# Linear attention: four low-part subtractions per group of heads move from GpSimd to VectorE

### Which function is being tuned?

```python
def _L1_attn_ref(hidden_states, qkv_w, out_w, gate_w, norm_w):   # 32 heads of 128
    qkv = silu(hidden_states @ qkv_w.T)
    q, k, v = ...                                   # per head
    ...
    # block by block, equal to a decayed causal product:
    scores = einsum('bhnd,bhmd->bhnm', cq, ck) * diag_decay
    intra = einsum('bhnm,bhmd->bhnd', scores, cv)
    inter = einsum('bhnd,bhde->bhne', cq * q_decay, kv)
    ...
    xf = attn * rsqrt(mean(attn * attn, axis=-1) + EPS)
    normed = norm_w * xf
    gate = sigmoid(hidden_states @ gate_w.T)
    return gate * normed @ out_w.T
```

### What was edited?

For all groups but the first, POOL no longer makes the low parts of k, v, q and g; DVE makes them, at the place of the W step in its own walk through the plan. Before it subtracts, DVE waits for ACT's high part, and for the matmuls of the previous group that read the old low part. Nothing else moves; for the first group POOL still makes them.

```diff
@@ c_vector, in the W step
                                                      in1=cw(m, 0)[:, i, :].bitcast(F32), op0=ALU.mult,
                                                      op1=ALU.subtract).then_inc(cw_ready[m], 1)
+                    elif g:
+                        made, n = {"k": ("k_made", PAIR_HEADS), "v": ("v_made", 2)}.get(m, ("qg_made", 1))
+                        dve.wait_ge(cw_high[m], g + 1)
+                        dve.wait_ge(c[made], n * g)
+                        less(dve, cw_lo_all[:, flat[m]], c_stage_all[:, flat[m]], cw_hi_all[:, flat[m]]
+                             ).then_inc(cw_ready[m], 1)
                     continue
@@ c_gpsimd
-                if step[0] == "W" and step[1] != "o":
+                if step[0] == "W" and step[1] != "o" and step[2] == 0:
                     m, g = step[1:]
```

### Where does the old version spend its time?

One profiled execution on the slowest core, in us unless ns is written; L12 is line 12 of the kernel. 1 busy time (PEld: TensorE's weight loads), 2 busy tenths in 40 slices (PEclk: granted clock), 3 DMA queues, 4 the chain that ended last, 5 costly groups with the idle time before them and its releaser, 6 DMA issues.

```text
span 1705.9 us, 28233 instructions; the slowest of 8 cores (1611.4 to 1705.9 us)
## 1 busy us (share of the span) xinstructions
PE 1561.9 (92%) x10556; PEld 1428.2 (84%) x10556; DVE 1206.0 (71%) x2212; ACT 1071.8 (63%) x1701; POOL 909.9 (53%) x774
## 2 busy tenths in 40 slices
PE   6899999999889998989898999989897999999987
PEld 5787888887889898889898989889895888888885
DVE  4677767676667777777776777777776477776766
ACT  3554454455666666776766666766764677767765
POOL 2455555555566667666666666666502345555520
PEclk9999999999999999999999999999998999999988
DMA  5122222211322222222222222222220544454543
GB/s 138 21 52 71 71 67 65 51 17 28 100 53 63 55 53 65 53 54 64 53 61 57 53 53 65 53 63 54 52 87 7 179 149 148 149 149 149 154 155 107
DMA packets 102216, 133.80 MB, mean 78 GB/s; under 512 B 27104, under 2 KB 70112, under 8 KB 102080
## 3 DMA queue, kind: packets, MB, share of 16 engines
q1 hardware_dynamic: 79552, 129.12, 24.2%
q0 software_dynamic: 22528, 2.86, 6.0%
HBM read 131.31 MB, written 0.62 MB: 77 GB/s over the span
## 4 chain that ended last, share of the span: by engine, by line
PE 75%; DVE 11%; ACT 7%; issue 5%; another core or an unknown queue 1%; DMA 1%; SPq 0%; ACTq 0%; DVEq 0%
PE banks L1065 36%; PE bank L462 6%; PE bank L464 6%; PE bank L463 6%; PE banks L462 5%; PE banks L463 5%; PE banks L464 5%; DVE plain_b L1255 2%; PE banks L715 2%; DVE plain_c L1646 2%; DVE banks L1241 1%; PE bank L1423 1%; DVE plain_c L1643 1%; PE bank L1093 1%; ACT L1541 1%
## 5 line engine op out<-in xcount | busy, mean ns | idle before, releaser
L1022 POOL DMA_INDIRECT a_rows<-in_codebook_dram,codes_at x576 | 603.9, 1048 | 412.6 <-PE bank L464 149.7
L1065 PE MATMUL banks<-rounded_b 128*128 128x256 f32 x5568 | 704.7, 286 | 3.9 <-ACT rounded_b L1164 3.0
L1065 PEld LDWEIGHTS banks<-rounded_b 128*128 128x128 f32 x5568 | 687.6, 193 | 10.8 <-issue 4.9
L1241 DVE COPY_PREDICATED banks<-plain_b,banks 128x512 f32<-128x512 int32 x348 | 242.4, 697 | 199.6 <-PE banks L1065 153.6
L1174 ACT ACTIVATE plain_b<-banks 128x512 f32<-128x512 f32 x348 | 208.2, 598 | 232.1 <-DVE banks L1241 136.0
L468 POOL TENSOR_TENSOR rounded_cl<-plain_cw,rounded_cw 128x1024 fp32r<-128x1024 f32 x64 | 164.5, 2590 | 248.9 <-ACT rounded_cw L1411 248.9
L1255 DVE COPY_PREDICATED plain_b<-plain_b 128x1024 f32<-128x1024 int32 (+3 forms) x352 | 249.6, 709 | 1.7
L1164 ACT ACTIVATE rounded_b<-fp_b,one 128x1024 fp32r<-128x1024 f16 x174 | 198.9, 1143 | 0.1
L1156 ACT ACTIVATE fp_b<-fp_b,less_row 128x1024 f16<-128x1024 f16 x174 | 198.4, 1140 | 0.0
L1022 POOL DMA_INDIRECT early_b<-in_codebook_dram,codes_at x128 | 140.8, 1100 | 68.9 <-PE banks L1065 38.4
L1230 DVE TENSOR_SCALAR rounded_b<-fp_b,row_number 128x1024 fp32r<-128x1024 f16 x174 | 131.7, 757 | 1.4 <-PE bank L464 1.4
(11 more groups left out here) (202 smaller groups left out, 2971.4 us busy)
## 6 DMA issues: line engine op xcount, KB each, us to landing
fp_b<-code_rows_dram SPq DMA_DIRECT2D x87, 512.0 KB
a_rows<-in_codebook_dram,codes_at POOLq DMA_INDIRECT x576
plain_a<-in_w_q_dram SPq DMA_DIRECT2D x8, 1024.0 KB
plain_a<-in_w_o_dram SPq DMA_DIRECT2D x8, 1024.0 KB
plain_cw<-in_l_k_dram SPq DMA_DIRECT2D x16, 512.0 KB, 6.0
plain_cw<-in_l_v_dram SPq DMA_DIRECT2D x16, 512.0 KB, 4.2
plain_cw<-in_l_q_dram SPq DMA_DIRECT2D x16, 512.0 KB, 4.3
plain_cw<-in_l_g_dram SPq DMA_DIRECT2D x16, 512.0 KB, 4.1
```

Of the source, the lines that this page charges most:

```text
L1022: pool.indirect_dma_start(fetched(t)[0:m, at:at + CODE], None, codebook, bass.IndirectOffsetOnAxis(ap=codes_at[0:m, t, c:c + 1], axis=0)). ...
L1065: op = pe.matmul(candidates(n)[:, strip, :], row_hot[:, m % HOT_RING, blk, at:at + P], part[:, blk, :], start=blk == 0 and i == 0, stop=bl ...
L1241: dve.copy_predicated(candidates(n)[:, :, 0:half], mask[:, LEVELS - 1, first + at:first + at + STRIPS].unsqueeze(2).to_broadcast([P, STRIP ...
```

### How fast was the old version?

| what | value |
|---|---|
| time, median of 3 runs | 1709.01 us (1698.47 to 1721.22) |
| profiled execution, its own time | 1707.7 us |
| its span on the slowest core | 1705.9 us (the 8 cores: 1611.4 to 1705.9) |
| busy over the span: PE, DVE, ACT, POOL | 92%, 71%, 63%, 53% |
| busy from 1400 to 1440 us: PE, DVE, ACT, POOL | 38.10, 27.86, 27.43, 20.76 us, granted clock 1.00 |

### What happened to the run time?

Run time went up by 3.7%.

| what | before | after |
|---|---|---|
| time, median | 1715.12 us (4 runs, 1698.47 to 1722.62) | 1777.47 us (4 runs, 1773.0 to 1830.9) |
| ratio after to before | | 1.0369, 95% interval 1.0261 to 1.0476 |
| profiled execution, its span | 1705.9 us | 1773.3 us |
| linear-attention stage, core 3 | 326.2 us | 391.7 us |

The change made the kernel slower by 3.7%. It grew by 65.5 us, which is all that the span lost (67.4 us) but for 2 us.

The account below looks back on a forecast made before the run. The prediction took in-order PE to set the linear-attention stage's pace. Both places' waits lie in series on PE, 4.1 us for each of 15 groups, adding 61 us, for 1770 us, range 1742 to 1800.

Parts of the forecast that it names:

- DVE's price: Linear-attention stage: a low-part subtraction of 1024 columns costs DVE 1.25 us, four per group adding 5 us to DVE.
- The end of the contention: Multiplication of the first head's scores on DVE: 1.4 us come back per group once Pool is not busy beside it.
- First place: q, g, k subtractions ahead of the first head's scores' reduction: it begins 4 us later, V's second half some 2.7 us later.
- Second place: v's subtraction ahead of the step that finishes y: the transpose on PE starts 1.4 us later per group.
- The clock: PE in the linear-attention stage: a falling clock in the new gaps would add to the waits; no size given.
- strongest way to the other side: DVE subtracts in idle time because ScalarE's high parts come early enough; only the contention's end shows, 1.4 us per group, 1688 us.

### Why the total was right and three of its terms were not

The forecast was 1770 us, 61 us more than the 1709.01 us known then, and the kernel took 1777.47 us, 62 us more than the 1715.12 us of its own runs before. The main cause is the place of the subtractions in DVE's order, not their amount: with the same subtractions on DVE, only later in its order, the kernel took 1689.79 us, and the linear-attention stage 306.7 us against 391.7 us with the change and 326.2 us before it. In the place that the change gave them PE waited 48.6 us more for the scores' reduction and 8.1 us more at the y transposes, 13.6 us less at the second half of V, and lost 22.1 us to matmuls at the half clock.

- **DVE's price.** A subtraction of 1024 columns was forecast at 1.25 us, worked out from 0.69 us for 512; it measured 1.22 us. Right.
- **The end of the contention.** The forecast gave back 1.4 us at the multiplication of the first head's scores, as GpSimd no longer reads beside it. Its mean went from 1752 to 692 ns over both heads (2.08 to 0.69 us at the first one), while the reduction, which reads PSUM, stayed at 1215 and 1220 ns. Right. The Trainium skill says in "SBUF — State Buffer", section "Who interferes with whom", that a DVE instruction with two SBUF inputs contends with a GpSimd instruction that reads SBUF, and one with at most one SBUF input, outside the two-port modes, does not; the trace agrees with both halves, by these two numbers.
- **First place: the subtractions for q, g and k ahead of the reduction of the first head's scores.** The forecast had the reduction begin 4 us later and, through it, the second half of V come 2.7 us later per group. The reduction began 3.7 us later against ACT's high parts (4.5 in place of 0.8 us behind their start). The wait took another form: not the second half of V but the second head's scores, one step earlier, wait for the reduction, 48.6 us more, and the 13.6 us at V went in return. Net 35.0 us, 2.3 us per group, against 40.5 us forecast. That the subtractions delay the reduction was right; the wait at which PE would meet the delay was wrong, as the forecast left out that the second head's scores wait for that reduction to free their banks. The net came near only because the longer wait took up the 13.6 us that PE had waited at V.
- **Second place: the subtraction for v ahead of the reduction and multiplication that finish y.** Forecast 1.4 us per group, 21 us; the y transposes waited 8.1 us more in all, 0.5 us per group. The forecast took ACT's part from the old timeline. In the new one ACT was free sooner: it took the queries' activation 0.2 us after PE began the product of scores and values (1440.02 and 1439.82) where it had been 0.8 us (1418.72 and 1417.90), and so made v's high part 0.6 us earlier against PE. This term was mis-sized, by a factor of 2.6.
- **The clock.** The forecast said that a falling clock would add to the waits and put no number to it. It was the second largest term: the matmuls of the stage took 22.1 us longer, at half the clock (0.50) for 6.1 us of work behind a 3.4 us wait in one of the groups where it lasted longest, and with PE's wait filled by unused matmuls the mean clock was 0.99 and the stage 22.3 us shorter than with the change. The Trainium skill, "TensorE: Matmul & The Clock Gate", section "HAM oscillation — how this bites in real kernels", describes the same pattern, a wait in every tile after which each tile starts at the low clock; the trace agrees, with a stretch at the low clock behind 13 of the 14 waits of 3.1 to 3.4 us.

So the waits came to 43 us where the forecast had 61, and the clock, left out of the sum, brought 22: 65.5 us in the stage. That the total agreed is luck: the waits were forecast too large by about as much as the clock, which was missing, cost. The forecast's strongest way to the other side, 1688 us if only the end of the contention were left, is what the kernel with the later order showed (1689.79 us, a ratio of 0.987 where 1688 to the 1709 us known then is 0.988): not because ACT's high parts came early, but because the subtractions stood behind the work that PE waits for.

With v's subtraction alone moved later the stage took 389.6 us, with q's, g's and k's alone 317.0 us. So the first place made nearly all of the loss: moving those three gains 74.7 us, v alone 2.1 us, or 10.3 us (317.0 to 306.7) once the other three are out of the way.

### What carries over to other kernels?

Work that moves to another in-order engine must be placed in that engine's order by who needs its result and when, and behind whatever the bounding engine waits for; here the same 70 us of work cost 65 us in one place and gained 20 in another. When a forecast puts gaps of about 3 us into PE's work, as here,, price the matmuls behind the gap at half the clock as well: here that was a third of the loss. And an average busy share (DVE 70% of the stage before) tells nothing of this: with the change DVE stood idle for 65 us ahead of the moved work, nearly all of it ahead of v's subtraction, and still PE waited 50 us in the same stage for a reduction that stood behind the other three.

### What did the runs show of the hardware that was not expected?

With the change, 13 of 14 waits of 3.1 to 3.4 us were followed by a fall of the granted clock from 1.00 to 0.50, in one of the longest cases for 6.1 us of dense matmuls. Unused matmuls in the wait held the mean clock at 0.99 and made the stage shorter by 22.3 us, though they added 43.4 us of PE work. And when v's subtraction alone was moved later, the wait taken away (7.9 us at the y transposes) came back almost whole as slower matmuls (6.6 us), with the mean clock falling from 0.93 to 0.89 and the time at the low clock growing from 58 to 82 us. The scores' waits were the same 50.0 us in both kernels; what sets how long the clock stays low was not tried.
